# Table reads in fours, transposes three pairs ahead, scatters moved, and products that nobody reads

## The chip, the cores and the metric

The kernel runs on one core of a Trainium2 chip. The metric is the device time of one execution in microseconds (us). Five engines work side by side, each with its own instruction stream, and wait for one another on semaphores: TensorE (PE in the profile; PEld is its weight load), VectorE (DVE), ScalarE (ACT), GpSimd (POOL, "Pool" below) and SyncE (SP). A name with a q (SPq, ACTq, PEldq) is the engine's sequencer, which issues DMAs and handles registers.

## The reference

Two transformer blocks over 2048 tokens of 128 numbers, each sub-block added to x after a layer norm:

- `x = x + attention(norm(x))`: eight heads with two numbers each for q and k, softmax over all 2048 keys of leaky scores, times `gamma`, plus its own input.
- `x = x + ffn(norm(x))`: 64 experts, the six best of a token by `sigmoid(x @ gate_w) + gate_bias`; an expert is `(silu(x @ g) * (x @ u)) @ d` with 96 hidden numbers, weighted and summed, and a shared expert of 192 is added.
- `x = x + lookup(norm(x))`: a linear layer gives 32 indices and 32 softmax weights per token; the numbers at these indices in the first token of the batch are weighted and summed to a scalar, which is sent through `W_out`.
- `x = x + ffn2(norm(x))`: 8 experts of 512 hidden numbers, the best two of each token.

Only the chosen experts are computed, so the rows of a token have to be brought together by expert.

## The kernel before

The stages follow one another, in chunks of 512 tokens (`NC` is 4).

**Attention** (to 477 us). Scores, a leaky step, an exponential and the values, 256 steps. Beside it Pool normalises the finished chunks, chooses their experts and scatters their rows into blocks of 128 rows per expert in DRAM (`slots0_scratch`). For the last chunk this chain stands alone: `sums_turned`, `rows_turned`, `gates0`, `counts0` on TensorE, with steps of Pool, VectorE and ScalarE between, then 24 scatters. VectorE then computes `table`, 512 whole numbers in one partition: the expert of each tile of 128 rows in the first half, the block where its rows lie in the second.

**Expert pairs** (557 to 733 us). 80 pairs of tiles (`PAIRS0`). Per pair i:

- SyncE (`pair_in`) and ScalarE (`odd_in`) read the tile's block number from `table` into a register and load one tile each into `XP` (six buffers). SyncE also stores the results (`pair_out`), and issues the loads of W1GU and W1D behind the first six pairs.
- TensorE transposes both tiles (`pair_turned`, L641), VectorE copies them from PSUM to `XQ` (L1395, two buffers).
- Pool reads the tile's expert and copies its gate and up weights to `WQ` (L1097, four buffers).
- TensorE computes gate and up products (`pair_gates`, L653 and L655), ScalarE the silu (L947), VectorE the product HP (L1433), TensorE the down products (`pair_down`, L669) with the weight picked by a register, ScalarE copies the result to `YP` (L928).
- VectorE does one step of finding the tokens' weights per pair (`weights_matched`), in the pairs 2 to 54.

The order on TensorE is written out by hand: in iteration i it reads the two experts of pair i (`pair_experts`), then issues the gates of pair i + 1, the transposes of pair i + 2, the down products of pair i. The order on VectorE is HP of pair i, copy of XQ of pair i + 2, a matching step. On ScalarE it is the silu of pair i, the copy YP of pair i - 1, the load of pair i + 6.

A value is read with a bound (`value_load(..., min_val, max_val)`): in the trace each is a load into a register (TENSOR_LOAD), a step in registers (FUSED_REGOPS) and an assert (SEQ_ASSERT).

**Lookups** (735 to 972 us). Pool gathers the six results of each token (`gathers`, L1110), VectorE adds them up (`combined`, L1448). Then per chunk q: transposes (`chunk_turned`, L693), index and weight layer (`offsets`, L702), indices by VectorE (`lookup_index`), a transpose (`weights_turned`, L746), selections by narrow products (`fills`, L767, L760, L769), table products (L773, L774), the product with `W_out` (`lookup`), X added up by VectorE (`looked_up`), which marks `x_lookup`. The router of chunk q - 1 (`router1`, L711, and `counts1`) runs inside chunk q. Pool computes the scales of both norms (`chunk_scale`) and scatters the rows of a chunk to their second experts (`chunk_dispatch`, L1128, eight indirect DMAs). Its order at the end: gathers of chunk 3, two scales, scatters of chunks 0 and 1, the last scale, scatters of chunks 2 and 3.

**Second experts** (997 to 1106 us). 39 tiles, dense on TensorE, then the end of 21 us. The change doesn't touch it.

TensorE's matmuls write to banks of PSUM; a product whose bank is written again before it is read has no effect on the result.

Of the kernel before, what the change touches and what calls it, by code (L numbers as in the profile page):

```python
# [12 lines left out]
P = 128  # L13
# [97 lines left out]
def build(nc, a, out):  # L111
# [12 lines left out]
    with ctx:  # L124
# [90 lines left out]
        XP = [sb(f"XP{i}", [P, 2, P], f32, experts) for i in range(NXP)]  # L215
        XQ = [sb(f"XQ{i}", [P, 2 * P], f32, experts) for i in range(2)]
        WQ = [sb(f"WQ{i}", [P, 2 * H0], f32, experts) for i in range(4)]
# [82 lines left out]
        def pair_banks(u):  # L300
            return bank(2 * (u % 3), 2)

        @block.sync
        def _(sp):
# [52 lines left out]
            load(W0D[:, :, :], a["w0d"], "w0d_loaded")  # L357

            def pair_in(i):

                if i >= NXP:
                    sp.wait_ge(sem("pair_turned"), i - NXP + 1)
                block = sp.value_load(table[0:1, 2 * P + 2 * i:2 * P + 2 * i + 1], min_val=0, max_val=BLOCKS0)
                sp.dma_start(XP[i % NXP][:, 0, :], slots0_dram[ds(block, 1)].squeeze(0)).then_inc(
                    sem(f"xp_loaded{i % NXP}"), 16)
# [46 lines left out]
        def _(pe):  # L412
            mm = nc.tensor.matmul
            ident = cf("ident")

            def transpose_norm(l):
# [175 lines left out]
            sums_turned(NC - 1, 0, 6)  # L592
            sums_turned(NC - 1, 1, 7)
            rows_turned(NC - 1, 0)
            gates0(NC - 1, 1)
            counts0(NC - 1, 2)
            totals = PS[:, 3 * BANK:3 * BANK + E0]
# [46 lines left out]
            def pair_gates(i):  # L644

                pe.wait_ge(sem("xq_ready"), i + 1)
                pe.wait_ge(sem("wq_ready"), 2 * i + 2)
                if i >= 2:
                    pe.wait_ge(sem("pair_hidden"), i - 1)
                for k in range(2):  # L650
                    x = slice(k * P, (k + 1) * P)
                    w = WQ[(2 * i + k) % 4]
                    mm(PS[0:H0, (2 + i % 2) * BANK + k * P:(2 + i % 2) * BANK + (k + 1) * P], w[:, 0:H0], XQ[i % 2][:, x],  # L653
                       start=True, stop=True)
                    last = mm(PS[0:H0, (4 + i % 2) * BANK + k * P:(4 + i % 2) * BANK + (k + 1) * P], w[:, H0:2 * H0], XQ[i % 2][:, x],  # L655
                              start=True, stop=True)
                last.then_inc(sem("pair_gates"), 1)

            def pair_experts(i):

                return [pe.value_load(table[0:1, 2 * i + k:2 * i + k + 1], min_val=0, max_val=E0 - 1) for k in range(2)]

# [13 lines left out]
            pair_turned(0)  # L676
            pair_turned(1)
            pair_gates(0)
            for i in range(PAIRS0):
                experts = pair_experts(i)  # L680
                if i + 1 < PAIRS0:
                    pair_gates(i + 1)
                if i + 2 < PAIRS0:
                    pair_turned(i + 2)
                pair_down(i, experts)

# [91 lines left out]
            def lookup(q):  # L778
# [9 lines left out]
                last.then_inc(sem("lookup_psum"), 1)  # L788

            for q in range(NC):  # L790
                if q >= 1:
                    chunk_turned(2 * q - 1, "xn3_ready", q - 1, 2)
                chunk_turned(2 * q, "xn2_ready", q, 0)
                if q >= 1:
                    router1(q - 1)
                offsets(q)
                if q == 0:
                    tables()
                else:
# [54 lines left out]
        def _(act):  # L854
# [68 lines left out]
            def pair_out(i):  # L923

                act.wait_ge(sem("pair_down"), i + 1)
                if i >= NYP:
                    act.wait_ge(sem(f"yp_kept{i % NYP}"), 16 * (i // NYP))
                nc.scalar.copy(YP[i % NYP][:, :, :], PS[:, (6 + i % 2) * BANK:(6 + i % 2) * BANK + 2 * P].rearrange(  # L928
                    "p (k d) -> p k d", d=P)).then_inc(sem("yp_ready"), 1)

            def odd_in(i):

                if i >= NXP:
                    act.wait_ge(sem("pair_turned"), i - NXP + 1)
                block = act.value_load(table[0:1, 2 * P + 2 * i + 1:2 * P + 2 * i + 2], min_val=0, max_val=BLOCKS0)
                act.dma_start(XP[i % NXP][:, 1, :], slots0_dram[ds(block, 1)].squeeze(0)).then_inc(
                    sem(f"xp_loaded{i % NXP}"), 16)
# [78 lines left out]
        def _(pool):  # L1016
# [76 lines left out]
            for j in range(2 * PAIRS0):  # L1093
                expert = pool.value_load(table[0:1, j:j + 1], min_val=0, max_val=E0 - 1)
                if j >= 4:
                    pool.wait_ge(sem("pair_gates"), j // 2 - 1)
                gp.tensor_copy(WQ[j % 4][:, :], W0GU[:, ds(expert, 1), :].squeeze(1)).then_inc(sem("wq_ready"), 1)  # L1097

# [46 lines left out]
            chunk_dispatch(2)  # L1145
            chunk_dispatch(3)
# [12 lines left out]
        def _(dve):  # L1159
# [230 lines left out]
            def pair_turned_out(i):  # L1390

                dve.wait_ge(sem("pair_turned"), i + 1)
                if i >= 2:
                    dve.wait_ge(sem("pair_gates"), i - 1)
                v.tensor_copy(XQ[i % 2][:, :], PS[:, (i % 2) * BANK:(i % 2) * BANK + 2 * P]).then_inc(sem("xq_ready"), 1)  # L1395

# [30 lines left out]
            pair_turned_out(0)  # L1427
            pair_turned_out(1)
            for i in range(PAIRS0):
# [5 lines left out]
                if i + 2 < PAIRS0:  # L1435
                    pair_turned_out(i + 2)
                if 2 <= i < 2 + MATCHES:
# [279 lines left out]
```

## Time and profile before

| | |
|---|---|
| median of 3 runs | 1128.81 us (1125.14 to 1131.85) |
| the profiled execution | 1129.28 us, span 1127.5 us |
| mean granted TensorE clock | 0.826 of full |
| busy, share of the span | TensorE 67%, VectorE 61%, ScalarE 39%, Pool 35% |
| the chain that ended last | TensorE 49%, VectorE 26%, issue 11% |

The profile is of one execution. A busy share is a mean over stages that have different limits, so the stages are read one by one. The granted clock is the share of TensorE's full 2.4 GHz that it was allowed in a stretch. "Issue" is time in which an engine waited for nothing that the profile shows, as for its own sequencer.

### The profile page before, as it was taken

Reading aid. Unit: us, or ns where it says so; the run is one execution under the profiler, and the core shown is the slowest. Engines: PE = TensorE matmul, PEld = TensorE weight load, DVE = VectorE, ACT = ScalarE, POOL = GpSimd, SP = SyncE. Lnnn points to the kernel's source line nnn. Section 1 sums busy time; section 2 is a strip of 40 time slices with the busy share of each in tenths; the row PEclk is TensorE's granted clock in tenths of the full one; section 3 lists DMA queues with packets and bytes.
Section 4 is the critical chain, followed back from the end, with each engine's and each line's share of the span. In section 5 each row is a group of like instructions: output and inputs, shape, how many; then the busy total and the mean of one; then the engine's idle time right before and its main releaser. Section 6 shows DMA issues by size and latency. Waiting matters only on the chain.

```text
span 1127.5 us, 18639 instructions
## 1 busy us (share of the span) xinstructions
PE 754.3 (67%) x5996; PEld 432.0 (38%) x5996; DVE 693.3 (61%) x1389; ACT 441.1 (39%) x570; POOL 394.0 (35%) x505
## 2 busy tenths in 40 slices
PE   4542899988988888726587778801354354469993
PEld 2201222222222222213477778701131322269993
DVE  5788899998998898743255553323363655234442
ACT  1340588767767776600033333300000001045551
POOL 5000000224225324447033333267444526435553
PEclk9755799999999999958699999955565665679997
DMA  4999999999601000151644444311111101113335
GB/s 162 298 298 298 298 386 310 290 301 309 210 1 36 22 1 25 34 121 47 255 116 122 121 118 131 114 51 49 30 31 35 38 23 41 35 38 50 50 51 133
DMA packets 79485, 143.17 MB, mean 127 GB/s; under 512 B 10320, under 2 KB 73136, under 8 KB 77632
## 3 DMA queue, kind: packets, MB, share of 16 engines
q1 hardware_dynamic: 55088, 119.33, 34.6%
q0 software_dynamic: 12784, 17.40, 6.6%
q10 hardware_dynamic: 11520, 5.25, 1.7%
q8 instruction: 52, 0.85, 0.3%
q14 instruction: 41, 0.34, 0.1%
HBM read 116.76 MB, written 101.34 MB: 193 GB/s over the span
## 4 chain that ended last, share of the span: by engine, by line
PE 49%; DVE 26%; issue 11%; ACT 4%; another core or an unknown queue 4%; DMA 2%; POOL 2%; SPq 1%; POOLq 1%; ACTq 0%; DVEq 0%
PE PS L518 9%; PE PS L503 7%; PE PS L825 6%; PE PS L493 5%; PE PS L653 5%; DVE PS L1319 4%; PE PS L655 3%; ACT PB L903 3%; PE PS L835 3%; DVE X L1448 3%; DVE XQ L1395 3%; DVE small L1244 2%; DVE hm L1227 2%; PE PS L641 2%
## 5 line engine op out<-in xcount | busy, mean ns | idle before, releaser
L1319 DVE TENSOR_SCALAR PS<-PS 128x1024 f32<-128x1024 f32 x256 | 304.2, 1228 | 26.7 <-PE PS L493 24.9
L903 ACT ACTIVATE PB<-PS 128x1024 f32<-128x1024 f32 x256 | 260.0, 1025 | 138.1 <-PE PS L503 130.7
L518 PE MATMUL PS<-PB,VS 128*32 128x256 f32 x2048 | 165.1, 395 | 1.7 <-ACT PB L903 1.7
L1076 POOL DMA_INDIRECT slots_scratch<-XN,slot x96 | 93.9, 978 | 76.4 <-ACT PB L903 55.1
L493 PE MATMUL PS<-QS,KP 64*128 64x512 bf16 x512 | 101.1, 392 | 23.1 <-ACT PB L903 18.1
L503 PE MATMUL PS<-QM,KP 64*128 64x512 bf16 x512 | 101.3, 392 | 14.1 <-DVE PS L1319 14.0
L1097 POOL COPY WQ<-W0GU 128x192 f32 x160 | 59.9, 375 | 135.0 <-PE PS L655 107.1
L1110 POOL DMA_INDIRECT GB<-y_scratch,slotc x96 | 92.0, 958 | 36.3 <-issue 28.6
L1395 DVE COPY XQ<-PS 128x256 f32<-128x256 f32 x80 | 34.0, 425 | 94.8 <-PE PS L641 94.8
L653 PE MATMUL PS<-XQ,WQ 128*96 128x128 f32 x320 | 65.9, 288 | 29.8 <-DVE XQ L1395 24.8
L1085 POOL TENSOR_TENSOR X<-X,TQ 128x256 f32<-128x256 f32 x8 | 5.8, 725 | 225.9 <-DVE TQ L1270 225.9
L1153 POOL DMA_INDIRECT sums_scratch<-YO,XG x39 | 60.8, 1558 | 59.3 <-DVE YO L1641 58.1
L825 PE MATMUL PS<-XTT,WB 128*128 128x128 f32 x624 | 77.8, 279 | 0.0
L825 PEld LDWEIGHTS PS<-XTT,WB 128*128 128x128 f32 x624 | 74.6, 196 | 0.2 <-issue 0.2
L947 ACT ACTIVATE SP<-PS 96x256 f32<-96x256 f32 x80 | 30.5, 381 | 102.6 <-PE PS L655 101.9
L503 PEld LDWEIGHTS PS<-QM,KP 64*128 64x128 bf16 x512 | 24.6, 93 | 118.7 <-DVE PS L1319 79.3
L518 PEld LDWEIGHTS PS<-PB,VS 128*32 128x32 f32 x2048 | 40.6, 108 | 72.1 <-issue 69.8
L655 PE MATMUL PS<-XQ,WQ 128*96 128x128 f32 x320 | 62.1, 276 | 0.0
L1448 DVE SCALAR_TENSOR_TENSOR X<-GB,wtok,X 128x128 f32<-128x128 f32 x96 | 33.7, 351 | 41.6 <-DMA GB<-y_scratch,slotc 27.9
L653 PEld LDWEIGHTS PS<-XQ,WQ 128*96 128x96 f32 x320 | 42.4, 165 | 42.3 <-DVE XQ L1395 42.3
L958 ACT COPY XT<-PS 128x512 f32<-128x512 f32 x8 | 4.7, 587 | 134.5 <-PE PS L693 90.3
L693 PE MATMUL PS<-CF,XN 128*128 128x128 f32 x32 | 8.9, 434 | 68.4 <-DVE XN L1461 68.4
(264 smaller groups left out, 1204.4 us busy)
## 6 DMA issues: line engine op xcount, KB each, us to landing
y_scratch<-YP SPq DMA_DIRECT2D x80, 128.0 KB, 1.8
slots_scratch<-slots_scratch SPq DMA_DIRECT2D x1, 8768.0 KB
W0GU<-in_w0gu SPq DMA_DIRECT2D x1, 6144.0 KB, 40.2
XP<-slots_scratch SPq DMA_DIRECT2D x80, 64.0 KB, 1.8
XP<-slots_scratch ACTq DMA_DIRECT2D x80, 64.0 KB, 2.0
W1GU<-in_w1gu SPq DMA_DIRECT2D x1, 4096.0 KB, 13.1
W0D<-in_w0d SPq DMA_DIRECT2D x1, 3072.0 KB, 16.6
XG<-slots_scratch SPq DMA_DIRECT2D x39, 68.5 KB
```

The costliest lines, as they stand in the source:

```text
L493: last = mm(bank(2 * (u % 3) + k), KP[g][hp][r, n * P:(n + 1) * P], QS[g][r, c * CH:(c + 1) * CH], start=True, stop=True)
L503: last = mm(bank(2 * (u % 3) + k), KP[g][hp][r, n * P:(n + 1) * P], QM[g][r, c * CH:(c + 1) * CH], start=False, stop=True, skip_group_chec ...
L518: last = mm(PS[32 * j:32 * j + 32, at + q.start:at + q.stop], VS[:, n, g * HG + j, :], PB[u // 2 % 3][:, 2 * (j % 2) + j // 2, q], start=( ...
L653: mm(PS[0:H0, (2 + i % 2) * BANK + k * P:(2 + i % 2) * BANK + (k + 1) * P], w[:, 0:H0], XQ[i % 2][:, x], start=True, stop=True)
L655: last = mm(PS[0:H0, (4 + i % 2) * BANK + k * P:(4 + i % 2) * BANK + (k + 1) * P], w[:, H0:2 * H0], XQ[i % 2][:, x], start=True, stop=True)
L825: last = mm(PS[:, at + k * P:at + (k + 1) * P], WB[j % 2][:, w], XTT[j % 2][:, :], start=True, stop=True)
L903: A(PB[u // 2 % 3][:, 2 * hp:2 * hp + 2, :], pair_banks(u).rearrange("p (j q) -> p j q", j=2), ACT.Exp).then_inc(sem("exp_done"), 1)
L1076: gp.indirect_dma_start(slots0_dram.rearrange("b p d -> (b p) d"), bass.IndirectOffsetOnAxis(ap=slot0[:, t, k:k + 1], axis=0), XN[:, t, 0: ...
L1110: gp.indirect_dma_start(GB[:, t, k, :], None, y0_dram.rearrange("b p d -> (b p) d"), bass.IndirectOffsetOnAxis(ap=slotc[:, t, k:k + 1], ax ...
L1319: TS_(pair_banks(u), pair_banks(u), 4.0, 0.0, ALU.mult, ALU.max).then_inc(sem("relu_done"), 1)
L1395: v.tensor_copy(XQ[i % 2][:, :], PS[:, (i % 2) * BANK:(i % 2) * BANK + 2 * P]).then_inc(sem("xq_ready"), 1)
L1448: step(STT(X[:, t, :], GB[:, t, k, :], wtok[:, t, k:k + 1], X[:, t, :], ALU.mult, ALU.add))
```

## The change

1. A helper `four_loaded` reads four neighbouring table entries with one call, each with the old bounds. TensorE, Pool, SyncE and ScalarE use it, every second pair (Pool: every fourth tile). SyncE and ScalarE each use two of the four.
2. A third buffer XQ (in the space of TQ, idle by then), and transposes and copies three pairs ahead instead of two.
3. On ScalarE the load of pair i + 6 is issued ahead of the copy YP of pair i - 1.
4. Pool scatters chunk 0 before the two scales, and chunk 2 before the last scale.
5. TensorE issues products that nobody reads (`spare`: a 128 x 128 identity times 128 x 512, bf16) at eight places where it would wait, some behind an added wait.

```
+            def four_loaded(engine, row, n, top):
+                at = row * 2 * P + 4 * n
+                loaded = nc.values_load_multi_w_load_instructions(table[0:1, at:at + 4],
+                             engines=(engine,), min_val=0, max_val=top)
+                return loaded[1]
 pair_in (SyncE), and odd_in (ScalarE) likewise
+                if i % 2 == 0:
+                    blocks = four_loaded(mybir.EngineType.SP, 1, i // 2, BLOCKS0)
                 if i >= NXP:
                     sp.wait_ge(sem("pair_turned"), i - NXP + 1)
-                block = sp.value_load(table[0:1, 2 * P + 2 * i:2 * P + 2 * i + 1], ...)
-                sp.dma_start(XP[i % NXP][:, 0, :], slots0_dram[ds(block, 1)].squeeze(0))
+                sp.dma_start(XP[i % NXP][:, 0, :], slots0_dram[ds(blocks[2 * (i % 2)], 1)].squeeze(0))
 TensorE, end of attention
+            def spare(n, b):
+                for _ in range(n):
+                    mm(bank(b), cb("identb"), cb("selb"), start=True, stop=True)
             sums_turned(NC - 1, 1, 7)
+            pe.wait_ge(sem("o_taken"), 2 * NC)
+            spare(24, 5)
             rows_turned(NC - 1, 0)
             gates0(NC - 1, 1)
+            spare(18, 5)
             counts0(NC - 1, 2)
 TensorE, pairs
             pair_turned(1)
+            pair_turned(2)
             pair_gates(0)
             for i in range(PAIRS0):
-                experts = pair_experts(i)
+                if i % 2 == 0:
+                    experts = four_loaded(mybir.EngineType.PE, 0, i // 2, E0 - 1)
                 if i + 1 < PAIRS0:
                     pair_gates(i + 1)
-                if i + 2 < PAIRS0:
-                    pair_turned(i + 2)
-                pair_down(i, experts)
+                if i + 3 < PAIRS0:
+                    pair_turned(i + 3)
+                pair_down(i, experts[2 * (i % 2):2 * (i % 2) + 2])
 TensorE, lookups
+            pe.wait_ge(sem("moments2"), 1)
+            spare(8, 2)
             for q in range(NC):
                 if q >= 1:
+                    pe.wait_ge(sem("x_lookup"), q)
+                    spare(14, 0)
                     chunk_turned(2 * q - 1, "xn3_ready", q - 1, 2)
 ...
+                pe.wait_ge(sem("ol_taken"), q + 1)
+                spare(17, 0)
                 weights_turned(q)
+                spare(4, 0)
                 fills(q)
                 lookup(q)
+            pe.wait_ge(sem("x_lookup"), NC)
+            spare(14, 0)
             chunk_turned(2 * NC - 1, "xn3_ready", NC - 1, 2)
             router1(NC - 1)
             counts1(NC - 1)
+            spare(14, 0)
 ScalarE, pairs
+                if i + NXP < PAIRS0:
+                    odd_in(i + NXP)
                 if i >= 1:
                     pair_out(i - 1)
-                if i + NXP < PAIRS0:
-                    odd_in(i + NXP)
 Pool, end of the lookups
+            pool.wait_ge(sem("padded"), 48)
+            chunk_dispatch(0)
             chunk_scale(2 * NC - 3, "moments3", NC - 2)
             chunk_scale(2 * NC - 2, "moments2", NC - 1)
-            pool.wait_ge(sem("padded"), 48)
-            chunk_dispatch(0)
             chunk_dispatch(1)
+            chunk_dispatch(2)
             chunk_scale(2 * NC - 1, "moments3", NC - 1)
-            chunk_dispatch(2)
             chunk_dispatch(3)
```

## Rows read from the trace of the kernel before

**Rows 1.** Windows: length, busy of PE, PEld, DVE, ACT, POOL (instructions), PEclk, DMA, GB/s.
```profile
477.00:502.00 25.00, 6.47 (x46) 4.51 (x42) 9.71 (x39) 2.84 (x4) 8.48 (x14) 0.62 0.57 126
560.00:680.00 120.00, 96.01 (x754) 87.62 (x754) 63.38 (x159) 40.37 (x107) 41.95 (x108) 0.98 0.41 116
...
827.60:872.00 44.40, 16.71 (x47) 8.97 (x48) 23.04 (x95) 4.05 (x8) 25.70 (x28) 0.50 0.15 42
```
**Rows 2.** Chain of waits in the pairs: start, length, what.
```profile
643.96 0.32 issue
```
**Rows 3.** Timeline of a pair: start, length, engine, line, operation [idle before, releaser].
```profile
639.85 0.43 PE L653 MATMUL PS<-XQ,WQ 128*96 128x128 f32 x2 [0.34 <-DVE XQ L1395]
...
641.10 0.35 POOL L1097 COPY WQ<-W0GU 128x192 f32 x1 [1.05 <-PE PS L655]
...
641.79 0.50 POOL L1097 COPY WQ<-W0GU 128x192 f32 x1 [0.34 <-issue]
641.99 0.41 DVE L1433 TENSOR_TENSOR HP<-PS,SP 96x256 f32<-96x256 f32 x1
...
644.28 0.43 PE L653 MATMUL PS<-XQ,WQ 128*96 128x128 f32 x2 [0.34 <-DVE XQ L1395]
```
**Rows 4.** TensorE's table reads by line: count, nanoseconds min/median/max, first and last start.
```profile
L661 PEldq TENSOR_LOAD <-table x160: 293/302/525, 559.6 to 730.4; - x160
L661 PEldq FUSED_REGOPS  x160: 151/151/165, 560.2 to 730.7; - x160
L661 PEldq SEQ_ASSERT  x160: 18/18/28, 560.4 to 730.9; - x160
```
**Rows 5.** Timeline, the product HP of pairs 4, 52 and 79.
```profile
570.82 0.41 DVE L1433 TENSOR_TENSOR HP<-PS,SP 96x256 f32<-96x256 f32 x1
...
677.35 0.41 DVE L1433 TENSOR_TENSOR HP<-PS,SP 96x256 f32<-96x256 f32 x1
...
730.79 0.42 DVE L1433 TENSOR_TENSOR HP<-PS,SP 96x256 f32<-96x256 f32 x1 [1.48 <-PE PS L669]
```
**Rows 6.** Timeline from the end of attention to the first pair.
```profile
478.74 0.63 PE L532 MATMUL PS<-CF,OT 128*128 128x128 f32 x4 [0.80 <-ACT OT L885]
...
481.22 0.48 DVE L1270 SCALAR_TENSOR_TENSOR TQ<-PS,gam,og 128x256 f32<-128x256 f32 x1
...
488.67 1.09 PE L541 MATMUL PS<-CF,XN 128*128 128x128 f32 x4 [7.78 <-POOL XN L1046]
...
490.43 1.97 PE L548 MATMUL PS<-gw,XT 128*128 128x64 f32 x8 [0.68 <-ACT XT L890]
...
497.94 0.39 PE L557 MATMUL PS<-chosen,CB 128*128 128x256 bf16 x1 [5.53 <-DVE chosen L1300]
...
557.45 0.66 PE L641 MATMUL PS<-CF,XP 128*128 128x128 f32 x2 [8.20 <-DMA XP<-slots_scratch]
```
**Rows 7.** Timeline of the lookups, TensorE and VectorE.
```profile
835.55 1.72 PE L711 MATMUL PS<-gw,XT 128*128 128x8 f32 x8
...
863.28 0.29 DVE L1449 BATCH_NORM_STATS2 stats<-X 128x6 f32<-128x128 f32 x1 [1.05 <-DVE X L1448]
...
948.83 0.60 PE L767 MATMUL PS<-TI,CB 32*128 32x512 bf16 x1 [2.26 <-issue]
...
949.23 1.05 PE L767 MATMUL PS<-TI,CB 32*128 32x512 bf16 x2
...
958.81 1.91 PE L774 MATMUL PS<-OH,BD 128*128 128x512 f32 x2
...
961.48 1.02 PE L774 MATMUL PS<-OH,BD 128*128 128x512 f32 x2
```
**Rows 8.** Timeline at the end of the lookups, Pool and the last slots.
```profile
928.94 0.23 POOL L1118 TENSOR_SCALAR rstd<-moments 128x4 f32<-128x4 f32 x1 [20.91 <-DVE moments L1454]
...
981.83 0.17 DVE L1572 TENSOR_SCALAR slot<-top 128x8 int32<-128x8 f32 x1
...
982.78 0.96 POOL L1128 DMA_INDIRECT slots_scratch<-XN,slot  x1 [1.02 <-issue]
```

More of the change, by code:

```diff
@@ L215, in build @@
         XP = [sb(f"XP{i}", [P, 2, P], f32, experts) for i in range(NXP)]
-        XQ = [sb(f"XQ{i}", [P, 2 * P], f32, experts) for i in range(2)]
+        XQ = [sb(f"XQ{i}", [P, 2 * P], f32, experts) for i in range(2)] + [TQ[:, 0:2 * P]]
         WQ = [sb(f"WQ{i}", [P, 2 * H0], f32, experts) for i in range(4)]
@@ L301, in pair_banks @@
             return bank(2 * (u % 3), 2)
+        def four_loaded(engine, row, n, top):
+            at = row * 2 * P + 4 * n
+            loaded = nc.values_load_multi_w_load_instructions(table[0:1, at:at + 4], engines=(engine,), min_val=0, max_val=top)
+            return loaded[1]
         @block.sync
@@ L357, in _ @@
             load(W0D[:, :, :], a["w0d"], "w0d_loaded")
+            blocks = ()
             def pair_in(i):
+                nonlocal blocks
+                if i % 2 == 0:
+                    blocks = four_loaded(mybir.EngineType.SP, 1, i // 2, BLOCKS0)
                 if i >= NXP:
                     sp.wait_ge(sem("pair_turned"), i - NXP + 1)
-                block = sp.value_load(table[0:1, 2 * P + 2 * i:2 * P + 2 * i + 1], min_val=0, max_val=BLOCKS0)
-                sp.dma_start(XP[i % NXP][:, 0, :], slots0_dram[ds(block, 1)].squeeze(0)).then_inc(
+                sp.dma_start(XP[i % NXP][:, 0, :], slots0_dram[ds(blocks[2 * (i % 2)], 1)].squeeze(0)).then_inc(
                     sem(f"xp_loaded{i % NXP}"), 16)
@@ L652, in pair_gates @@
                     w = WQ[(2 * i + k) % 4]
-                    mm(PS[0:H0, (2 + i % 2) * BANK + k * P:(2 + i % 2) * BANK + (k + 1) * P], w[:, 0:H0], XQ[i % 2][:, x],
+                    mm(PS[0:H0, (2 + i % 2) * BANK + k * P:(2 + i % 2) * BANK + (k + 1) * P], w[:, 0:H0], XQ[i % 3][:, x],
                        start=True, stop=True)
-                    last = mm(PS[0:H0, (4 + i % 2) * BANK + k * P:(4 + i % 2) * BANK + (k + 1) * P], w[:, H0:2 * H0], XQ[i % 2][:, x],
+                    last = mm(PS[0:H0, (4 + i % 2) * BANK + k * P:(4 + i % 2) * BANK + (k + 1) * P], w[:, H0:2 * H0], XQ[i % 3][:, x],
                               start=True, stop=True)
                 last.then_inc(sem("pair_gates"), 1)
-            def pair_experts(i):
-                return [pe.value_load(table[0:1, 2 * i + k:2 * i + k + 1], min_val=0, max_val=E0 - 1) for k in range(2)]
             def pair_down(i, experts):
@@ L929, in pair_out @@
                     "p (k d) -> p k d", d=P)).then_inc(sem("yp_ready"), 1)
+            blocks = ()
             def odd_in(i):
+                nonlocal blocks
+                if i % 2 == 0:
+                    blocks = four_loaded(mybir.EngineType.Activation, 1, i // 2, BLOCKS0)
                 if i >= NXP:
                     act.wait_ge(sem("pair_turned"), i - NXP + 1)
-                block = act.value_load(table[0:1, 2 * P + 2 * i + 1:2 * P + 2 * i + 2], min_val=0, max_val=BLOCKS0)
-                act.dma_start(XP[i % NXP][:, 1, :], slots0_dram[ds(block, 1)].squeeze(0)).then_inc(
+                act.dma_start(XP[i % NXP][:, 1, :], slots0_dram[ds(blocks[2 * (i % 2) + 1], 1)].squeeze(0)).then_inc(
                     sem(f"xp_loaded{i % NXP}"), 16)
@@ L1093, in _ @@
             for j in range(2 * PAIRS0):
-                expert = pool.value_load(table[0:1, j:j + 1], min_val=0, max_val=E0 - 1)
+                if j % 4 == 0:
+                    experts = four_loaded(mybir.EngineType.Pool, 0, j // 4, E0 - 1)
                 if j >= 4:
                     pool.wait_ge(sem("pair_gates"), j // 2 - 1)
-                gp.tensor_copy(WQ[j % 4][:, :], W0GU[:, ds(expert, 1), :].squeeze(1)).then_inc(sem("wq_ready"), 1)
+                gp.tensor_copy(WQ[j % 4][:, :], W0GU[:, ds(experts[j % 4], 1), :].squeeze(1)).then_inc(sem("wq_ready"), 1)
             for i in range(NYP):
@@ L1392, in pair_turned_out @@
                 dve.wait_ge(sem("pair_turned"), i + 1)
-                if i >= 2:
-                    dve.wait_ge(sem("pair_gates"), i - 1)
-                v.tensor_copy(XQ[i % 2][:, :], PS[:, (i % 2) * BANK:(i % 2) * BANK + 2 * P]).then_inc(sem("xq_ready"), 1)
+                if i >= 3:
+                    dve.wait_ge(sem("pair_gates"), i - 2)
+                v.tensor_copy(XQ[i % 3][:, :], PS[:, (i % 2) * BANK:(i % 2) * BANK + 2 * P]).then_inc(sem("xq_ready"), 1)
             match = XT[:, 0:TOP0 * E0].rearrange("p (k e) -> p k e", e=E0)
@@ L1428, in _ @@
             pair_turned_out(1)
+            pair_turned_out(2)
             for i in range(PAIRS0):
@@ L1434, in _ @@
                    ALU.mult).then_inc(sem("pair_hidden"), 1)
-                if i + 2 < PAIRS0:
-                    pair_turned_out(i + 2)
+                if i + 3 < PAIRS0:
+                    pair_turned_out(i + 3)
                 if 2 <= i < 2 + MATCHES:
```

## The prediction

> **What bounds the kernel now.** I read the windows first, then the chain of waits inside the largest stage that the change touches, then the timeline and the sequencer's own instructions there. [rows 1] gives three stages: in the 120 us window of the expert pairs TensorE is busy for 96 us at a granted clock of 0.98 of 2.4 GHz; at the end of attention the clock is 0.62 on the mean, and in a stretch of the table lookups 0.50, its lower level (1.2 GHz), with TensorE busy for 17 of 44 us. So the pairs are dense and the other two are chains of short steps at half clock.
>
> In the pairs the chain of waits [rows 2] goes from the copy XQ to the next gate products through 0.32 us of "issue": the copy is done at 643.96, and TensorE starts at 644.28 although nothing visible holds it. What holds it is its sequencer. After HP is done, the down products of that pair are issued, then two values are read from the table, and only then the next gate products. [rows 3] has the lengths: HP ends at 641.99 + 0.41 = 642.40, the next-but-one gates start at 644.28, 1.88 us later. [rows 4] fills them: a read is a load of 0.302, a check of 0.151 in registers and an assert of 0.018. The loop closes over two pairs: gates at 639.85, HP done at 642.40 (2.55 later, behind VectorE's copy XQ and a matching step), 1.88, gates of the pair after next at 644.28: 4.43 us, 2.22 a pair. [rows 5] agrees: HP goes from 570.82 to 677.35 in 48 pairs (2.22), and from there to 730.79 in 27 pairs (1.98), where the matching steps have run out. The XQ copy is not in this loop with any force: it ends 0.32 before the gates start.
>
> **The reads of four.** The price of one read with its gaps: Pool's two copies of WQ start 0.69 apart [rows 3] with one read and one address step between; at the lengths of [rows 4] that leaves about 0.06 a gap. So a read is 0.30 + 0.06 for the load and 0.15 + 0.02 + 0.12 = 0.29 for its check, 0.65 together, 1.30 for the two of a pair. What a load of four values costs no row shows: between 0.30 (one trip) and 4 x 0.302 = 1.21. Nor whether the four are checked singly (1.16) or in one step (0.29). I take one trip and four checks: the load is the same instruction with a longer access, and each value is a register with bounds of its own, as in the rows. That is 0.36 + 1.16 = 1.52 every second pair, in place of 1.30 in every pair.
>
> For the sequencer's total that halves the reads. But the path doesn't run over the total. The read of four stands where the two stood, after the down products of an odd pair and before the gates of the next odd pair, and that loop of 4.43 us now holds 1.52 instead of 1.30. The even pairs, which read nothing, gain slack: their gates follow at once, and they wait for the odd ones. So two pairs take 4.43 + 0.2, 0.1 us more per pair; over 77 pairs in the steady state **+7.7 us**. The last 27 pairs go through the same loop without the matching step, 3.96 in two pairs, and it grows by the same. What is late next is nothing new: HP of the odd pair.
>
> The same reads stand on SyncE, ScalarE and GpSimd. Pool has four buffers and starts its copies two pairs early, so its reads are hidden by about 3 us of lead. On SyncE and ScalarE half of the four values are not used: 3 x 1.52 against 6 x 0.65 for the first six pairs. That delays SyncE's W1 loads, which are queued behind six reads, by about 0.7 us, and TensorE's first transposes wait for the XP loads behind them (8.20 us of idle before 557.45). In the steady state ScalarE's read of an even pair (1.52, and 0.5 for the DMA) now stands ahead of the copy YP; the down products wait for YP only two pairs later, so 2 us are covered by 4.6. Without that cover they would be on the loop.
>
> **Three ahead.** XQ(i+3) is still copied in the same place of VectorE's order, between HP(i) and HP(i+1), so HP is not earlier; the wait that it removes, gates on XQ, ends before the sequencer's. Worth 0. It costs a third pair of transposes ahead of the first gates, two products at half clock, 0.5 us. With the 0.7 above the start is **+1.2 us**. If the reads were much shorter, XQ would be the next bound (gates 0.98, transposes 0.2, copy 0.44, two hops: about 1.9 us), and this edit would take it away.
>
> **Products that nobody reads.** A bf16 product of 512 columns takes 0.45 us at half clock: two in 1.05, one in 0.60 [rows 7]; so about 0.22 at full. At the end of attention TensorE is free from 481.70 (TQ done) to 488.67 [rows 6], 7.0 us; 24 products are 5.4 us at full clock, 10.8 at half. TensorE comes from dense work at full clock, so I take 5.4, and they fit. Then the transposes take 0.63 (four at full, L532) instead of 1.09, the gates half of 1.97, the counts some 0.3 less. The chain runs on through the scatters into the pairs, so all counts: **-1.7 us**. The 18 products lie in 492.4 to 497.94. At half clock both would overrun, by 3.8 and 2.6 us.
>
> In the lookups, 14 products after each X keep the clock for the transposes (-0.46) and the router (1.72 to about 0.9, -0.8). In chunks 1 and 2 VectorE then runs into steps that take 1.05 instead of 0.03 us while Pool gathers [rows 7]; there I keep 0.5 of 1.26 each, -1.0. In the last chunk nothing is gathered: -1.26, -0.46 for turning the weights, and of the eight wide products at 0.85 each (L774 at 958.81: two in 1.91; at full clock 1.02) six are at half clock, worth 2.6; I take 1.3, since the narrow products just ahead of them (L767, 32 rows of the array) are part of the stretch at 0.50 [rows 1], so that TensorE doesn't come to the wide ones from dense work. The last transposes and router: -1.3. Sum **-5.3 us**; bounds 0 (the clock falls between) and -12 (all wide products of four chunks at full clock). The last 14 end some 8 us before the next stage and do nothing.
>
> **The moved scatters.** The eight of the third block end just as the last slots are known: 981.83 + 0.17, and the next scatter starts at 982.78 [rows 8]. Gain at most 0.8. The first block goes into Pool's 20.91 us of idle before 928.94, beside VectorE's compares of chunk 2, whose steps slow down when Pool issues indirect DMAs (0 to 2 us). No scale is delayed: eight issues of 0.96 with a gap each are some 10 us. **-0.4 us.**
>
> **Sum.** -1.7 + 1.2 + 7.7 - 5.3 - 0.4 = +1.5 us on the profiled execution's 1129.28 us (span 1127.5), which lies 0.5 above the median: about **1130 us**, no change; own range 1123 to 1138.
>
> **Rivals.** (a) The checks are shared: one for four, 0.65 a read. Then two pairs lose 0.65 instead of gaining 0.2, 0.85 less, 38.5 times: -33 us, 1097; with the register steps fused but all there, about 1115. For it: the sequencer is the bound, and "three ahead" pays only then. Against: in [rows 4] there is a check to each load. (b) Slower: each register is a read of its own. 4 x 0.302 puts 0.91 more on the odd pairs' loop: +35 us, 1165; it decides from a load of 0.41 up: 0.11 more than one trip, 38.5 times, are +4 us, and with the +1.5 of the sum the kernel is slower by 0.5%. Against it: nothing in the rows; for it: the load is the longest part of a read. The Trainium skill speaks for this (Runtime: NRT & Kernel Launch, "Instruction fetch mechanics"): a register load costs about 0.2 us per register even in bulk; by it, as an estimate, the load is 0.8 us and the time 1149. The trace has single loads of 0.30, and none of four. (c) The spare products don't hold the clock, or run at half clock and overrun: the 5.3 and 1.7 are lost and 3 to 4 added at the end of attention: 1140.
>
> **How the numbers follow.** Forecast 0.42, (a) 0.32, (b) 0.13, (c) 0.13. A measurement of this kernel tells 0.5%, 5.6 us, from no change. Faster: (a), and 0.04 of the forecast: 0.36. Same: 0.30 of the forecast and 0.02 of (c): 0.32. Slower: the rest, 0.32. The range is 1094 to 1150: it leaves out part of (a) below and most of (b) above.
>
> **What would show it.** TensorE's load lines: 40 loads, their length, and 160 or 40 checks. HP to HP: 4.6 us in two pairs, uneven, by the forecast; under 3.8 by (a), over 5 by (b). Granted clock near 1.0 in 482 to 500, and full before each router. The scatter of the last block starts within 0.3 of its slots. A pair stage shorter by over 10 us makes the forecast wrong.

## The result and the profile after

The changed kernel takes 1150.6 us (median of 9 runs, 1144.44 to 1153.11), beside 1130.94 us of the kernel before in the same session: 1.0168 times as long, 95% interval 1.0145 to 1.0192. The forecast was 1130 us and no change. It is slower, and the time lies beyond the forecast's own range (1123 to 1138). The wide range over all rivals, 1094 to 1150, ends about where the time came out (1.0168 times the 1128.81 us that the prediction started from is 1147.8). That is luck: it reached so far for a slow load of four values and for products that run at half clock, and neither is what decided.

The page of the changed kernel: its span, the granted clock by fortieths of the span, and the chain that ended last, by engine.
```profile
span 1148.3 us, 19035 instructions
...
PEclk9755899999999999888799999855776758679997
...
PE 50%; DVE 20%; issue 13%; another core or an unknown queue 7%; ACT 5%; DMA 3%; POOL 2%; SPq 1%; POOLq 0%; ACTq 0%; DVEq 0%
```
TensorE is a little busier (69%, before 67%) and its clock higher (0.847 on the mean, 0.826 before), yet 20.8 us were added. A share of 7% of the chain has no releaser that the profile knows ("another core or an unknown queue").

Both traces have the same milestones, so the span splits exactly (differences of start or end times, after minus before, us):

| stretch | before | after | difference |
|---|---|---|---|
| start to Pool's first attention step X | 209.79 | 205.52 | -4.27 |
| from there to the first HP | 352.53 | 353.94 | +1.41 |
| first to last HP (pairs) | 168.47 | 172.84 | +4.37 |
| last HP to the first gather | 4.45 | 4.51 | +0.06 |
| first gather to the end of the last scatter (lookups) | 257.34 | 276.33 | +18.99 |
| from there to the end | 134.90 | 135.13 | +0.23 |
| sum | 1127.48 | 1148.27 | +20.79 |

The first row is not the change: both kernels run the same instructions there, and over the fourteen profiles of this case the point lies between 205.4 and 210.1. The second stretch varies too: with one and the same code up to the first pair it took 348.4 to 353.6 us in six profiles. What has to be explained is the pairs and, above all, the lookups.

The windows that answer to [rows 1] (length, busy of PE, PEld, DVE, ACT, POOL with instructions, PEclk, DMA, GB/s): end of attention, the pairs, one chunk of the lookups.
```profile
473.00:498.00 25.00, 16.04 (x70) 8.07 (x72) 10.53 (x39) 2.73 (x4) 9.02 (x15) 0.77 0.57 126
560.00:680.00 120.00, 91.97 (x746) 84.60 (x745) 64.81 (x157) 39.87 (x106) 35.09 (x106) 0.99 0.41 116
831.00:880.00 49.00, 20.54 (x77) 9.31 (x80) 23.33 (x94) 4.05 (x8) 25.68 (x28) 0.64 0.13 38
```
The clock rose where the unread products stand: 0.62 to 0.77 and 0.50 to 0.64.

**The lookups.** The 19 us come from the middle. From the first gather to X of chunk 0 the changed kernel takes 2.2 us more, from there to X of chunk 1 6.7 more (58.7, before 52.0), to X of chunk 2 13.5 more (61.4, before 47.9), to X of chunk 3 2.4 less (38.5, before 40.8), and from there to the last scatter 0.9 less.

The timeline of chunk 1 after the change: the last unread products, the four transposes of the weight tables, Pool's last gather, ScalarE's copy of these transposes, and the step on VectorE that needs it.
```profile
848.50 1.84 PEld L429 LDWEIGHTS PS<-CB 128*128 128x128 bf16 x9 [0.28 <-issue]
...
851.57 0.64 PE L762 MATMUL PS<-CF,TS 128*96 128x128 f32 x4 [0.74 <-DVE TS L1528]
...
866.33 0.94 POOL L1141 DMA_INDIRECT GB<-y_scratch,slotc  x1 [0.30 <-issue]
871.25 0.58 ACT L1006 CAST TI<-PS 64x512 bf16<-64x512 f32 x1 [24.58 <-remote]
...
873.20 0.75 DVE L1547 TENSOR_SCALAR OH<-PS,CF 128x512 f32<-128x512 f32 x1 [8.66 <-PE PS L783]
```
The transposes are faster than in the kernel before (0.64 against 1.09 us) and end at 852.21. ScalarE's copy TI needs only them, and starts at 871.25: 19.04 us later, and 4.0 us after the end of Pool's last gather. VectorE is idle for 8.66 us before the step OH that needs it. The trace also records when a semaphore was updated: that of these transposes at 871.22, 0.03 us ahead of the copy. So ScalarE is not slow; the update reaches it late. The same place of the kernel before:
```profile
850.94 1.09 PE L746 MATMUL PS<-CF,TS 128*96 128x128 f32 x4 [8.85 <-DVE TS L1496]
...
852.07 0.58 ACT L976 CAST TI<-PS 64x512 bf16<-64x512 f32 x1 [7.92 <-PE PS L746]
```
There TI follows the transposes by 0.04 us, although Pool gathers beside it too. In chunks 0 to 2 the distance from transposes to TI is 2.4, 19.0 and 16.2 us after the change, and 0.04 each before. In chunk 3, where Pool's last scatter had ended 3.3 us before the transposes did, it is 0.04 after the change as well (1.02 before, beside scatters). The chain of waits of the changed kernel puts it down like this (start, length, what):
```profile
846.66 24.56 another core or an unknown queue
```
Chunk 0 shows the like at another place. There 8 unread products stand ahead of the first transposes, while Pool gathers, and VectorE takes the offsets OL 19.8 us after TensorE's products for them (802.56, products done at 782.77):
```profile
802.56 0.42 DVE L1503 TENSOR_TENSOR OL<-PS,bol 128x256 f32<-128x256 f32 x1 [20.65 <-remote]
```
In all six profiled kernels with these 8 products it is 19.8 us, in the eight without them 4.1 to 4.4. It costs little: in the kernel before, OL comes at 783.40, but VectorE's steps behind it, each late while Pool gathers, last until 805.40; here they run from 802.56 to 808.45.

**The pairs.** TensorE's loads and checks, answering to [rows 4], and the gate products of two odd pairs and HP between them, answering to [rows 3].
```profile
L306 PEldq FUSED_REGOPS  x160: 146/148/165, 557.4 to 730.4; - x160
L306 PEldq SEQ_ASSERT  x160: 18/18/28, 557.6 to 730.6; - x160
L306 PEldq TENSOR_LOAD <-table x40: 327/331/526, 556.8 to 729.0; - x40
```
```profile
600.47 0.43 PE L671 MATMUL PS<-XQ,WQ 128*96 128x128 f32 x2 [1.13 <-DVE HP L1465]
...
602.68 0.41 DVE L1465 TENSOR_TENSOR HP<-PS,SP 96x256 f32<-96x256 f32 x1
...
604.15 0.41 DVE L1465 TENSOR_TENSOR HP<-PS,SP 96x256 f32<-96x256 f32 x1
605.01 0.43 PE L671 MATMUL PS<-XQ,WQ 128*96 128x128 f32 x2 [1.07 <-DVE HP L1465]
```
One load of four takes 0.331 us, and its four values are checked singly (160 checks, 40 loads). Two pairs take 605.01 - 600.47 = 4.54 us, 0.11 more than in [rows 3], and HP comes unevenly, after 1.47 and then after some 3.1.

### The profile page after: what moved, and what is told of

Read it like the earlier page. It is cut to its first block, busy times and chain, and to the rows that moved or that the text cites. A ratio compares the mean times of both kernels' runs of the same rounds, so it can differ in the third digit from the quotient of the medians.

```text
span 1148.3 us, 19035 instructions
## 1 busy us (share of the span) xinstructions
PE 793.4 (69%) x6189; PEld 448.3 (39%) x6200; DVE 694.6 (60%) x1389; ACT 441.3 (38%) x570; POOL 386.8 (34%) x505
## 4 chain that ended last, share of the span: by engine, by line
PE 50%; DVE 20%; issue 13%; another core or an unknown queue 7%; ACT 5%; DMA 3%; POOL 2%; SPq 1%; POOLq 0%; ACTq 0%; DVEq 0%
PE PS L533 9%; PE PS L518 7%; PE PS L851 6%; PE PS L508 5%; DVE PS L1350 4%; PE PS L671 4%; PE PS L673 3%; PE PS L861 3%; ACT PB L929 3%; PE PS L683 2%; PE PS L429 2%; PE PS L659 2%; DVE small L1275 2%; DVE hm L1258 2%
## 5 line engine op out<-in xcount | busy, mean ns | idle before, releaser
L429 PE MATMUL PS<-CB 128*128 128x512 bf16 x193 | 62.7, 490 | 66.9 <-DVE moments L1486 38.2
L1128 POOL COPY WQ<-W0GU 128x192 f32 x160 | 52.3, 355 | 148.4 <-PE PS L673 148.3
L1426 DVE COPY XQ<-PS 128x256 f32<-128x256 f32 x54 | 22.9, 425 | 68.9 <-PE PS L659 68.9
L429 PEld LDWEIGHTS PS<-CB 128*128 128x128 bf16 x204 | 23.7, 121 | 99.6 <-issue 43.3
L671 PE MATMUL PS<-XQ,WQ 128*96 128x128 f32 x216 | 43.6, 284 | 25.5 <-DVE HP L1465 24.3
L954 ACT COPY YP<-PS 128x256 f32<-128x256 f32 x80 | 29.9, 373 | 67.6 <-issue 52.0
```

Source lines behind the costliest of these rows:

```text
L429: mm(bank(b), cb("identb"), cb("selb"), start=True, stop=True)
L1128: gp.tensor_copy(WQ[j % 4][:, :], W0GU[:, ds(experts[j % 4], 1), :].squeeze(1)).then_inc(sem("wq_ready"), 1)
```

## Experiments

ScalarE's wait and the whole time were the two things looked at. The kernel before differs by up to 7.5 us from session to session (medians 1130.94, 1128.22, 1123.48, 1123.82), so times are compared within a session.

**First session: what stands behind the transposes, the scatters, the reads.**

`no_behind`, against the changed kernel:
```
                 weights_turned(q)
-                spare(4, 0)
```


> The changed kernel without the four unread products that stand right behind the transposes of the weight tables in each chunk of the lookups; all else as changed. Theory 1 (a late update): with products queued behind them, the transposes' semaphore update reaches ScalarE only when Pool stops issuing indirect DMAs (16 to 19 us late in chunks 1 and 2). Then ScalarE's copy TI here starts within 0.5 us of the transposes in every chunk, chunks 1 and 2 lose some 6 us each, and the time is about 1137 us. Rival (the update is late because Pool's DMAs happen to fall so, or the eight scatters put into chunk 2 are the whole of it): TI stays late, about 1150 us.

Measured: 1151.29 us (1146.51 to 1156.08), ratio to before 1.0211 [1.014, 1.0282]. TI still comes 3.1, 13.8 and 14.3 us after the transposes in chunks 0 to 2. Theory 1 falls.

`before_behind`, the same from the other side, against the kernel before:
```
                 weights_turned(q)
+                spare(4, 0)
```


> The kernel before with one thing added: four unread products behind the transposes of the weight tables in each chunk of the lookups. Theory 1: they alone make the update late in chunks 0 to 2, by the 2.2 and 6.7 us that chunks 0 and 1 lost and some 5 in chunk 2: 1143 to 1146 us, with TI at the end of the gathers. Rival (the other spare products, or the scatters, make it late): 1130 to 1132 us.

Measured: 1135.45 us, ratio 1.0052 [1.0022, 1.0083]. TI in chunk 1:
```profile
848.39 1.08 PE L751 MATMUL PS<-CF,TS 128*96 128x128 f32 x4 [5.72 <-DVE TS L1502]
...
849.51 0.58 ACT L982 CAST TI<-PS 64x512 bf16<-64x512 f32 x1 [4.78 <-issue]
```
TI is prompt in all chunks where it was prompt before, so the four products are not what makes it late. They are not free: the kernel is 0.5% slower, clear of the noise. The lookups are only 1.3 us longer (258.6); most of the rest lies behind the last scatter (138.9 us, before 134.9), in code that no run changes and that takes 134.9 to 138.9 us over the fourteen profiles. What the four products themselves cost is not shown.

`old_scatters`, the changed kernel with Pool's old order:
```
-            pool.wait_ge(sem("padded"), 48)
-            chunk_dispatch(0)
             chunk_scale(2 * NC - 3, "moments3", NC - 2)
             chunk_scale(2 * NC - 2, "moments2", NC - 1)
+            pool.wait_ge(sem("padded"), 48)
+            chunk_dispatch(0)
             chunk_dispatch(1)
-            chunk_dispatch(2)
             chunk_scale(2 * NC - 1, "moments3", NC - 1)
+            chunk_dispatch(2)
             chunk_dispatch(3)
```


> The changed kernel with Pool's scatters at the end of the lookups in their old order (first block behind both scales of chunk 2, third block behind the last scale). Theory 1: in chunk 2 the late update then comes when the gathers end, some 10 us sooner, and VectorE's six steps on X are not stretched by the scatters; the last block starts 1 us later: about 1141 us. Rival (the moved block only fills Pool's idle time): 1150 to 1151 us.

Measured: 1154.2 us, ratio 1.0226 [1.0148, 1.0303], so no gain. Half of the expectation came true and was given back: to X of chunk 2 it takes 52.1 us instead of 61.4, to X of chunk 3 47.1 instead of 38.5. In chunk 2 TI is now late by 3.2 us instead of 16.2, since Pool issues nothing more behind the gathers. But the first two blocks are then issued beside chunk 3, and there TI, which had been prompt, is late by 10.86 us. Chunk 3 with the old order:
```profile
962.12 0.60 PE L762 MATMUL PS<-CF,TS 128*96 128x128 f32 x4
...
969.87 0.96 POOL L1159 DMA_INDIRECT slots_scratch<-XN,slot  x1 [0.31 <-issue]
973.58 0.58 ACT L1006 CAST TI<-PS 64x512 bf16<-64x512 f32 x1 [15.69 <-remote]
```
and the same place of the changed kernel:
```profile
966.24 0.96 POOL L1159 DMA_INDIRECT slots_scratch<-XN,slot  x1 [0.30 <-issue]
...
969.87 0.60 PE L762 MATMUL PS<-CF,TS 128*96 128x128 f32 x4
970.51 0.58 ACT L1006 CAST TI<-PS 64x512 bf16<-64x512 f32 x1 [4.86 <-PE PS L762]
```
The delay follows Pool's indirect DMAs. In chunks 1 to 3 of these two kernels it ends 2.8 to 4.0 us after the last of them, gather or scatter. That Pool still issues one after the transposes is not needed: in chunk 0 of the changed kernel the transposes end 4.5 us after the last gather, and TI is still 2.4 us late, 6.9 us after that gather.

`single_reads`, the changed kernel with the reads of the kernel before (the same on SyncE, ScalarE and Pool):
```
-                if i % 2 == 0:
-                    experts = four_loaded(mybir.EngineType.PE, 0, i // 2, E0 - 1)
+                experts = [pe.value_load(table[0:1, 2 * i + k:2 * i + k + 1], min_val=0, max_val=E0 - 1) for k in range(2)]
```


> The changed kernel with the single table reads of the kernel before on SyncE, TensorE, ScalarE and Pool; three pairs ahead and all else stay. By the prediction's step, corrected by the trace (the pairs took 172.8 us from the first product HP to the last, before 168.5), the reads of four cost 4 us: the pairs are back at 168 to 169 and the time is 1145 to 1147 us. Rival (turning three ahead costs it, or ScalarE's new order): the pairs stay at 172 to 173, 1150 us.

Measured: 1144.2 us, ratio 1.0125 [1.0054, 1.0196]. HP of all pairs:
```profile
L1449 DVE TENSOR_TENSOR HP<-PS,SP x80: 357/411/423, 560.4 to 727.2; 96x256 f32<-96x256 f32 x80
```
727.2 - 560.4 = 166.7 us: 6.1 less than with reads of four, and 1.7 less than before. The lookups are as long as in the changed kernel (276.2).

**Second session: the clock, or the products as such.**

`narrow_spares`, against the changed kernel, for all unread products of the lookups (the helper `narrow` in place of `spare`; one of the places is shown):
```
+            def narrow(n, b):
+                for _ in range(n):
+                    mm(bank(b)[:, 0:32], cb("identb"), cb("selb")[:, 0:32], start=True, stop=True)
...
-                spare(17, 0)
+                narrow(17, 0)
```


> The changed kernel with the unread products of the lookups 32 columns wide in place of 512; their number, their places and the added waits stay. After the runs without products behind the transposes, where ScalarE's copy TI was late as before, two theories are left. Theory 2 (it depends on TensorE being busy and so at its full clock when the transposes run): narrow products don't raise the clock, the four transposes take 1.09 us as in the kernel before, TI follows within 0.2 us in all four chunks, and chunks 1 and 2 give back 6 to 13 us each: 1130 to 1135 us. Theory 3 (it depends on the count of products, or on the added waits, ahead of the transposes): TI stays 13 to 19 us late in chunks 1 and 2, and about 1150 us.

Measured: 1147.02 us (one run). Chunk 1:
```profile
851.26 1.09 PE L767 MATMUL PS<-CF,TS 128*96 128x128 f32 x4 [5.71 <-DVE TS L1533]
...
869.16 0.58 ACT L1011 CAST TI<-PS 64x512 bf16<-64x512 f32 x1 [23.12 <-remote]
```
The transposes are back at 1.09 us, the length at half clock, and TI is still 16.8 us late. Theory 2 falls: neither the clock nor a busy TensorE is needed.

`only_17`, against the kernel before:
```
+                pe.wait_ge(sem("ol_taken"), q + 1)
+                spare(17, 0)
                 weights_turned(q)
```


> The kernel before with one thing added: in each chunk of the lookups the wait for ol_taken and the 17 unread products ahead of the transposes of the weight tables. Theories 2 and 3 both expect TI late until Pool's gathers end in chunks 0 to 2 (2 us, 13 to 19 us and some 5 to 10 us), 1138 to 1145 us. If TI is prompt, the 14 products ahead of the other transposes have a part in it: 1129 to 1133 us.

Measured: 1143.42 us (one run; before 1123.48 in the session). TI is late by 4.0, 17.9, 6.1 and 9.4 us, in chunk 3 too, where the old order has 16 scatters beside it. The lookups take 273.0 us.

`no_17`, against the changed kernel:
```
-                pe.wait_ge(sem("ol_taken"), q + 1)
-                spare(17, 0)
                 weights_turned(q)
-                spare(4, 0)
```


> The changed kernel without the 17 products ahead of the transposes of the weight tables and the wait with them, and without the four behind; the 14 ahead of the row transposes and the 8 ahead of the first chunk stay. Theories 2 and 3: TI is prompt in all chunks, the transposes take 1.09 us, chunks 1 and 2 give back about 6 us each and what the moved scatters cost beside: 1135 to 1140 us. If TI stays late: 1150 us, and the 14 suffice.

Measured: 1132.64 us (one run), the lookups 259.6. Chunk 1:
```profile
849.10 1.09 PE L762 MATMUL PS<-CF,TS 128*96 128x128 f32 x4 [5.84 <-DVE TS L1525]
...
850.22 0.58 ACT L1003 CAST TI<-PS 64x512 bf16<-64x512 f32 x1 [4.92 <-PE PS L762]
```
TI is prompt in chunks 1 to 3 (0.04). In chunk 0, where 8 products ran while Pool was issuing, TI is 3.15 us late without the 17, and the offsets OL are late as in the changed kernel: VectorE takes them only at 799.23, after waiting 21.48 us. It costs little there, since the gathers run until 803 anyway. Of the 9 us that this run is above the kernel before in its session, the pairs, with reads of four, have 4.5 (172.95) and the lookups 2.3.
```profile
799.23 0.42 DVE L1500 TENSOR_TENSOR OL<-PS,bol 128x256 f32<-128x256 f32 x1 [21.48 <-remote]
```

`best1`, a version from the changed kernel: single reads, no unread products in the lookups, and
```
             chunk_scale(2 * NC - 2, "moments2", NC - 1)
             pool.wait_ge(sem("padded"), 48)
             chunk_dispatch(0)
             chunk_dispatch(1)
+            chunk_dispatch(2)
             chunk_scale(2 * NC - 1, "moments3", NC - 1)
-            chunk_dispatch(2)
             chunk_dispatch(3)
```
(this diff against the kernel before).


> A version from the changed kernel: single table reads as in the kernel before, three pairs ahead, the unread products at the end of attention, none in the lookups, and of the moved scatters only the third block, ahead of the last scale. From the runs: pairs 1.8 us shorter than before (168.5 to 166.7), end of attention 0.6 less, last block of scatters 1 less: 1124 to 1127 us. If turning three ahead only helped in that one profile: 1128 us.

Measured: 1126.81 us, ratio 1.0015 [0.9991, 1.004]. The pairs do take 166.9 us, but the lookups 262.3. With 24 scatters beside chunk 3 its chain has waits without a known releaser of its own, on ScalarE and VectorE:
```profile
947.65 0.59 ACT L987 COPY WE<-PS 128x512 f32<-128x512 f32 x1 [6.18 <-remote]
949.75 0.75 DVE L1521 TENSOR_SCALAR OH<-PS,CF 128x512 f32<-128x512 f32 x1 [4.90 <-remote]
```
From X of chunk 2 to X of chunk 3 it takes 48.2 us, before 40.8.

**Third session: the wait or the products; the scatters alone.**

`wait_only`, against the kernel before:
```
+                pe.wait_ge(sem("ol_taken"), q + 1)
                 weights_turned(q)
```


> The kernel before with one thing added: TensorE's wait for ol_taken ahead of the transposes of the weight tables, without any product. If the added wait is what makes the transposes' update late (theory 3a): TI late in chunks 0 to 2 until Pool stops issuing, 1138 to 1145 us, as with the wait and 17 products (1143). If it is the products (3b): TI within 0.2 us of the transposes and the time of the kernel before, 1123 to 1130 us.

Measured: 1130.62 us (one run), the lookups 261.4, TI prompt in all four chunks. This run lies 2.5 us above the highest run of the kernel before in the session (1128.13); where that is from was not followed.

`only_17_no_wait`, against the kernel before:
```
+                spare(17, 0)
                 weights_turned(q)
```


> The kernel before with 17 unread products ahead of the transposes of the weight tables in each chunk, without the wait for ol_taken. Theory 3a (the wait): TI prompt, 1123 to 1132 us. Theory 3b (the products): TI late, 1138 to 1145 us.

Measured: 1140.21 us (one run), the lookups 273.1, and in chunk 1:
```profile
843.24 0.64 PE L751 MATMUL PS<-CF,TS 128*96 128x128 f32 x4
...
857.39 0.95 POOL L1116 DMA_INDIRECT GB<-y_scratch,slotc  x1 [0.30 <-issue]
...
862.12 0.58 ACT L982 CAST TI<-PS 64x512 bf16<-64x512 f32 x1 [23.05 <-remote]
```
18.2 us late. So it is the 17 products, with the wait or without.

`before_scatters`, the kernel before with the order of scatters of the changed kernel (the diff of `old_scatters` the other way round):


> The kernel before with only Pool's scatters at the end of the lookups in the order of the changed kernel. The prediction's step: 0.4 us less, at most 2 more: 1123 to 1130 us. The rival from the runs (while Pool issues an indirect DMA the semaphore updates of VectorE and TensorE come late, so eight scatters more beside each of the last two chunks' chains stretch them): 5 to 10 us more between the first gather and the last scatter (before 257.3 us, 262.3 in the version with only the third block moved), 1130 to 1136 us.

Measured: 1127.24 us, ratio 1.0027 [1.0009, 1.0045]: 1 to 5 us slower. Of the lookups (258.7 us) chunk 1 to 2 takes 53.6 instead of 47.9, and chunk 2 to 3, with fewer scatters beside it, 37.2 instead of 40.8. The time goes from one chunk to the other, and a little is lost.

`best2`, as `best1` with the scatters in the old order:


> A version from the changed kernel: single table reads, three pairs ahead, the unread products at the end of attention; no products in the lookups and Pool's scatters in the old order. From the profiles: pairs 1.7 us shorter, end of attention 0.6 shorter, lookups as before: 2 us, 0.2% less than the kernel before. If the unread products at the end of attention or the order of ScalarE cost what the pairs gain: no difference.

Measured: 1124.16 us, ratio 0.9999 [0.9982, 1.0016]. The pairs take 166.8 us, but no difference can be measured over the whole. No version of these beats the kernel before.

## Why the prediction was wrong, step by step

**The lookups: the step that failed.** The prediction took 5.3 us off here, between 0 and -12, and measured were +19.0. It priced the unread products by the clock that they keep and by the time in which TensorE is free. It had also read, in [rows 7], that steps of VectorE start late while Pool gathers. What it left out is that TensorE's own updates to other engines can be late in the same way, and that products put into that time would make them so. 17 products alone, put into the kernel before, lengthen the lookups by 15.7 us (273.0 and 273.1 against 257.3; the profiles with the old scatters and no product ahead of these transposes lie at 254.5 to 261.4), as whole products, and narrowed in the changed kernel to 32 columns they still leave 273.8. Clock, width, the added wait and the products behind are excluded by runs; that Pool's indirect DMAs are needed is shown by chunk 3, which is late or prompt as the scatters are moved beside it or away. The upper bound of 0 stood for a clock that falls between the products and the work; a cost of the products themselves was not in it. That was the mis-set end of the range.

The gain was mis-sized too. The transposes of the weight tables did take 0.60 to 0.64 us instead of 1.09 in all four chunks, but the router took 0.96 instead of 1.72 in chunk 1 alone and 1.72 again in chunks 2 and 3. Nor were the wide products of chunk 3 faster, from which the prediction took 1.3: after a first pair at 2.08 us the next two take
```profile
977.41 1.92 PE L790 MATMUL PS<-OH,BD 128*128 128x512 f32 x2
979.11 1.91 PE L789 MATMUL PS<-OH,BD 128*128 128x512 f32 x2
```
and the kernel before has 1.91 [rows 7] and 1.12. Chunk 3 shows the gain by itself, since TI is prompt there. With the same order of scatters it takes 38.5 us with the products and 37.2 without (`before_scatters`). So nothing shows that the 2.4 us saved in chunk 3 are the products' doing.

What stays open is the mechanism. It takes no more than 8 products in chunk 0, and 4 behind the transposes don't make TI late; other counts were not tried. Whether the update itself or the last transposes are held up is not known either: its record is late (871.22), the records show the transposes done in 0.6 to 1.1 us, but the ends of matmuls are modelled, and the profile names no releaser. A late fetch of instructions is not seen: no packet of the two instruction queues lies within the waits for TI and OL in the changed kernel.

**The scatters: wrong sign, small.** Forecast -0.4; alone in the kernel before the move costs 0.27% [0.09, 0.45], some 3 us. The prediction allowed 0 to 2 us for steps that slow down beside indirect DMAs; the size of that cost was set too low (5.7 us to X of chunk 2, of which 3.6 come back in chunk 3), and Pool's idle time was taken for free.

**The reads of four: mechanism right, size near.** The parts of the working are in the trace: one trip (0.331 us against 0.302), four single checks, the odd pairs' loop as the bound, HP uneven. Rivals (a) and (b) are out: the checks are not shared, and the load is not four times one, which would be 1.21. The Trainium skill's rule that the prediction weighed (Runtime: NRT & Kernel Launch, "Instruction fetch mechanics", about 0.2 us for each register) would make the load 0.8; the trace does not agree, with 0.331, so that this rule's 1149 us lie close to the measured time by chance. The loss was forecast at 7.7 us; the reads measured +6.1 (172.84 against 166.73), and five profiles with reads of four lie within 172.7 to 173.2. That is 0.16 per two pairs rather than 0.20; against the kernel before, which turns two ahead, it is 0.11. The 6.1 are for the reads on all four engines together; no run tells TensorE's from the others'.

**Three ahead: priced at nothing, worth 1.7 us.** With single reads, the pairs take 166.7 to 166.9 in three profiles, and 168.4 to 169.3 in six without this part. The runs don't separate the third buffer from ScalarE's new order, which is in all three. So the pairs as a whole came out at +4.4 for the forecast's +7.7.

**The end of attention: right in three profiles, half of rival (c) in the others.** The products were to run at full clock and be done in 5.4 us. The timeline of the changed kernel:
```profile
475.58 1.12 PE L547 MATMUL PS<-CF,OT 128*128 128x128 f32 x4 [0.87 <-DVE TQ L1301]
...
477.97 7.76 PE L429 MATMUL PS<-CB 128*128 128x512 bf16 x23 [1.27 <-DVE TQ L1301]
...
481.20 3.14 POOL L1076 TENSOR_SCALAR XN<-X,moments,rstd 128x128 f32<-128x128 f32 x4
485.56 0.60 PE L556 MATMUL PS<-CF,XN 128*128 128x128 f32 x4
```
TensorE came to them at half clock in this run (the four products of L547 took 1.12, in [rows 6] the like ones of L532 0.63), took 7.76, and overran Pool's XN (done at 484.34) by 1.2 us. The transposes then gained 0.49. The step of -1.7 shrank to -0.6 between TQ and the end of Pool's last routing step (18.7 to 18.1 us). But eight profiled kernels have these products, and this is one outcome of three. From TQ's end to the first scatter the kernel before takes 19.7 us. It is 18.0, the forecast's -1.7, in `no_behind`, `single_reads` and `no_17`; there the first products take 5.35 to 6.5 us and don't hold up the transposes, as here in `no_17`:
```profile
476.14 5.35 PE L429 MATMUL PS<-CB 128*128 128x512 bf16 x24 [0.87 <-DVE TQ L1298]
```
It is 19.1 and 19.2 in the changed kernel and `old_scatters`, where they overran, and 19.4 to 19.5 in `narrow_spares`, `best1` and `best2`, where the gates ran at half clock (1.97 us) and the 18 products behind them overran. So the term was sized for the good case. The start of the pairs can't be told from the spread of that stretch.

Taken together: no rival had the mechanism that decided. Rival (c) expected the spare products to fail through the clock, and to cost 10 us; the 17 of the lookups failed through the waits of ScalarE, and cost some 16 to 20 (`only_17_no_wait` and `only_17` against the kernel before in their sessions, one run each).

## What to carry to other kernels

Work that nobody reads is not free because its engine is idle: it has to be priced by what it does to the updates that other engines wait for, above all beside indirect DMAs of Pool. Where a trace already has late steps beside such DMAs, put their whole duration into the range as a possible wait, for each engine whose result is needed in that time. And try such an edit on one place alone: 17 products in the kernel before gave in one run what the whole change hid. And where TI was prompt, in chunk 3, faster transposes did not make the chunk faster: ask first whether a step is the last that the next one waits for.

Reading several values in one load saves little when each is still checked singly (0.03 us more for the load, but four times 0.29 for checks and gaps), and it moves the reads of two pairs onto the loop of one.

## What the runs showed of the hardware that was not expected

- While Pool issued indirect DMAs back to back (one each 1.25 us), ScalarE's copy TI started 13.8 to 19.0 us after TensorE's transposes in chunk 1 in all seven profiled kernels with the 17 products ahead of them (wide or narrow, with or without the added wait), and 0.04 us after them in the seven without. It started 3.8 to 4.0 us after the end of the last gather; in chunk 0, where it was late by 1.9 to 4.0 us, it started 6.4 to 7.0 us after.
- With 8 products ahead, VectorE's step OL in chunk 0 came 19.8 us after TensorE's products for it in six profiles (19.79 to 19.85), while the gathers went on for about 3 us more.
- A register load of four neighbouring table entries took 0.331 us, of one 0.302.
- The same instructions from the start to attention's first Pool step took 205.4 to 210.1 us from one profile to the next. In the two main profiles the difference begins with the first dense products, which ran at the lower clock at first in one and at the full clock in the other (32 products of attention's first layer in 16.48 us before, 14.00 after).
